# One VectorE copy for the attention sums, and a later place for the transposes and down products of expert pairs

## The diff under test

The two halves of `pAV` now leave PSUM in one VectorE copy of 1024 columns to the new SBUF tile `av_rd`. The log, which ScalarE took out of PSUM before, is taken in `FM` from SBUF, in place, directly ahead of the exponential, with a drain between. The semaphore `s_fl` is gone; the first `AV` of the next block waits for the copy alone. In `main_order` the item `T` is placed 9.0 instead of 5.0 after `now`, and the first `D` of the pair 12.5 instead of 7.0, in the estimated microseconds of that function.

```diff
@@ main_order
                 r = q // 2
-                wait = [[now, ("GC", r)], [now + 5.0, ("T", r)], [now, ("TC", r)],
-                        [now + 7.0, ("D", q - 1)], [now, ("D", q)]]
+                wait = [[now, ("GC", r)], [now + 9.0, ("T", r)], [now, ("TC", r)],
+                        [now + 12.5, ("D", q - 1)], [now, ("D", q)]]
@@ buffers
-        rd = sbuf("rd", [128, 512], F32, l1)
-        av_sb = sbuf("av_sb", [128, 512], F32, l1)
+        av_rd = sbuf("av_rd", [128, 1024], F32, l1)
+        av_sb, rd = av_rd[:, 0:512], av_rd[:, 512:1024]
@@ m_pe, first AV of a block
                             else:
-                                tn.wait_ge(s_fl, p * 4 + js)
                                 tn.wait_ge(s_fc, p * 4 + js)
@@ m_act
-                    elif kind == "AV" and ent[3] == 4 * ent[2] + 3:
-                        p, js, kt = ent[1:]
-                        s.wait_ge(s_av, sc_no(p, js, kt) + 1)
-                        if p + js > 0:
-                            s.wait_ge(s_fn, p * 4 + js)
-                        tables.use(s, "natural_log_exp_and_others")
-                        s.activation(rd[:], pAV[:, 512:1024], ACT.Ln).then_inc(s_fl, 1)
                     elif kind == "FM":
                         p, js = ent[1:]
-                        s.wait_ge(s_fl, p * 4 + js + 1)
+                        s.wait_ge(s_fc, p * 4 + js + 1)
                         tables.use(s, "natural_log_exp_and_others")
-                        s.activation(rd[:], rd[:], ACT.Exp, scale=-1.0).then_inc(s_fe, 1)
+                        s.activation(rd, rd, ACT.Ln)
+                        s.drain()
+                        tables.use(s, "natural_log_exp_and_others")
+                        s.activation(rd, rd, ACT.Exp, scale=-1.0).then_inc(s_fe, 1)
@@ m_dve
-                        v.tensor_copy(av_sb[:], pAV[:, 0:512]).then_inc(s_fc, 1)
+                        v.tensor_copy(av_rd[:], pAV[:]).then_inc(s_fc, 1)
@@ m_dve, FM
-                        v.tensor_mul(attnout[:, c0:c0 + 512], av_sb[:], rd[:]
+                        v.tensor_mul(attnout[:, c0:c0 + 512], av_sb, rd
                                      ).then_inc(s_fn, 1)
```

More of the change, by code:

```diff
@@ L1555, in build_core_program @@
         s_nl = sem("s_nl")
-        s_fl = sem("s_fl")
         s_fc = sem("s_fc")
```

## What the kernel has to compute

```python
# layer 1, attention (16 heads of 64)
q = _l2norm(heads(Wq, bq)); k = _l2norm(heads(Wk, bk)); v = heads(Wv, bv)
scores = clip(einsum('bhqd,bhkd->bhqk', q, k) * SCALE, -5, 5)
scores = where(causal, -10000.0, scores)
attn = softmax(scores / TEMP, axis=-1)
out = einsum('bhqk,bhkd->bhqd', attn, v)
s = (out @ Wo.T + bo) * 0.5
# layer 1, 16 experts of 64 slots each, F = 2048
gate = gelu(einsum('besd,edf->besf', slots, Wg) + bg)
up = einsum('besd,edf->besf', slots, Wu) + bu
eout = einsum('besf,efo->beso', gate * up, Wd) + bd
g = silu(einsum('bns,bso->bno', combine, eout))
x = x + s * g
```

## Baseline

| what | value |
|---|---|
| median time of 3 runs | 3090.23 us (3089.29 to 3106.0) |
| the profiled execution: its own time | 3094.01 us |
| span of its slowest core (core 5) | 3092.4 us |
| spans of the 8 cores | 3016.8 to 3092.4 us |
| mean granted TensorE clock of core 5 | 0.917 |
| TensorE busy, whole span | 2569.3 us, 83% |
| VectorE busy | 1029.2 us, 33% |
| ScalarE busy | 978.3 us, 32% |
| share of the last-ending chain: TensorE, DMA, ScalarE, VectorE | 58%, 22%, 6%, 5% |
| first and last start of a weighted sum (`AV`) | 2171.1 and 2969.5 us |

### Profiler output for the unedited kernel

One profiled execution on the slowest core, in us unless ns is written; L12 is line 12 of the kernel. 1 busy time (PEld: TensorE's weight loads), 2 busy tenths in 40 slices (PEclk: granted clock), 3 DMA queues, 4 the chain that ended last, 5 costly groups with the idle time before them and its releaser, 6 DMA issues.

```text
span 3092.4 us, 48230 instructions; the slowest of 8 cores (3016.8 to 3092.4 us)
## 1 busy us (share of the span) xinstructions
PE 2569.3 (83%) x18275; PEld 1531.6 (50%) x18275; DVE 1029.2 (33%) x1411; ACT 978.3 (32%) x1250; POOL 554.1 (18%) x747
## 2 busy tenths in 40 slices
PE   2989689989899799998978788888776877777888
PEld 2764467756677577766655454333222322222333
DVE  4660112222224243211467342323333333232225
ACT  2112111111111111111254433223666665566322
POOL 0001112212122122211333111111111111111110
PEclk9999899999899899999998898998898888888988
DMA  9785958898898898455787999999999989899998
GB/s 212 140 145 163 195 120 150 162 198 154 141 161 174 149 180 154 83 44 110 220 266 216 145 156 167 178 170 178 179 174 169 176 163 175 142 175 174 177 193 276
DMA packets 148896, 518.16 MB, mean 168 GB/s; under 512 B 36111, under 2 KB 38575, under 8 KB 139074
## 3 DMA queue, kind: packets, MB, share of 16 engines
q0 software_dynamic: 101696, 370.62, 70.9%
q1 hardware_dynamic: 42514, 128.21, 12.9%
q10 hardware_dynamic: 4464, 16.25, 1.9%
HBM read 1149.16 MB, written 100.67 MB: 404 GB/s over the span
## 4 chain that ended last, share of the span: by engine, by line
PE 58%; DMA 22%; ACT 6%; issue 5%; DVE 5%; DVEq 1%; ACTq 1%; POOL 1%; another core or an unknown queue 1%; SPq 0%; POOLq 0%
PE pG L900 10%; DMA w_e<-wpk,gidx 10%; PE pY L928 10%; PE pU L900 10%; DMA ring<-w_in 4%; PE m_pa L1769 4%; PE m_pgu L1844 3%; PE m_pe L1876 2%; PE m_pav L1813 2%; PE m_pa L1790 2%; PE m_pa L1688 2%; ACT zoneB L1958 2%; PE pY L972 2%; PE m_pa L1717 2%; PE m_pav L1818 2%
## 5 line engine op out<-in xcount | busy, mean ns | idle before, releaser
L928 PE MATMUL pY<-w_e,hb 128*128 128x512 bf16 x1984 | 479.2, 385 | 63.6 <-DVE yt L1241 35.6
L1226 DVE TENSOR_TENSOR hb<-sl,pU 128x512 bf16<-128x512 bf16 x248 | 170.4, 687 | 919.8 <-PE pU L900 746.5
L1022 ACT ACTIVATE sl<-pG 128x512 bf16<-128x512 f32 x248 | 147.8, 596 | 1001.6 <-PE pG L900 772.5
L900 PE MATMUL pG<-xT,w_e 128*128 128x256 bf16 x2944 | 376.0, 284 | 91.1 <-DMA w_e<-wpk,gidx 90.1
L900 PEld LDWEIGHTS pG<-xT,w_e 128*128 128x128 bf16 x2944 | 296.6, 102 | 175.1 <-issue 101.5
L900 PE MATMUL pU<-xT,w_e 128*128 128x256 bf16 x2944 | 359.2, 276 | 0.0
L1958 ACT ACTIVATE zoneB<-m_pa 128x1024 bf16<-128x1024 f32 (+1 forms) x320 | 275.8, 900 | 231.3 <-PE m_pa L1790 227.1
L1326 POOL DMA_INDIRECT w_e<-wpk,gidx x184 | 183.8, 999 | 815.7 <-PE pY L928 714.0
L928 PEld LDWEIGHTS pY<-w_e,hb 128*128 128x128 bf16 x1984 | 194.7, 99 | 255.7 <-issue 80.2
L900 PEld LDWEIGHTS pU<-xT,w_e 128*128 128x128 bf16 x2944 | 292.6, 99 | 38.4
L1626 POOL DMA_DIRECT2D ring<-w_in x342 | 181.4, 542 | 663.0 <-PE m_pe L1876 318.7
(11 more groups left out here) (283 smaller groups left out, 2822.5 us busy)
## 6 DMA issues: line engine op xcount, KB each, us to landing
ring<-w_in POOLq DMA_DIRECT2D x342, 512.0 KB, 12.8
w1p_d<-w_in POOLq DMA_DIRECT2D x42, 512.0 KB
ring<-w1p_d POOLq DMA_DIRECT2D x42, 512.0 KB, 6.4
w_e<-x_in SPq DMA_DIRECT2D x24, 512.0 KB, 17.1
w_e<-wps POOLq DMA_DIRECT2D x8, 1536.0 KB
ys_d<-yt SPq DMA_DIRECT2D x23, 512.0 KB
ys_d<-yt ACTq DMA_DIRECT2D x23, 512.0 KB
s_d<-yt SPq DMA_DIRECT2D x16, 512.0 KB
```

What stands on the lines that cost most here:

```text
L900: ins = tn.matmul(pb[st % 2][:, i2 * TT:(i2 + 1) * TT], w_e[:, a:a + 128], rhs, start=(k == 0), stop=(k == NCH - 1))
L928: ins = tn.matmul(pY[tt][:, nn * 512:(nn + 1) * 512], hb[g % 3][:, k2 * TT + tt * 128: k2 * TT + tt * 128 + 128], w_e[:, a:a + 512], start ...
L1226: v.tensor_mul(hb[g % 3][:], sl[g % 2][:], pU[st % 2][:]).then_inc(s_hm, 1)
```

## A guess before measuring

TensorE's queue, 75 to 85% busy, was taken to set the time in causal attention. The terms 18 + 4 + 6 gave 28 us, less 4 us for the weight stream: 24 us off, 3066 us, range 3035 to 3096.

## Measured

The kernel now needs 0.7% more time.

The change makes the kernel slower: 3125.8 us as the median of nine runs beside 3101.9 us for the kernel before. In some executions of either kernel the cores of a die run at a lower clock; without those the ratio is 1.007, 95% interval 1.0048 to 1.0093, which is about 21 us. The prediction had 3066 us.

A forecast was written before the change was run, and what follows sets the result against it.

The forecast's parts named there:

- 18 us off for the later places: Causal attention: waits for gated product (15.7 us) and transposed copy (8.6 us), 24.3 us together, mostly hidden, 18 us off.
- 4 us off for the copy: Block ends in attention: log wait falls from 25 to about 12 us, others grow about 9, net 4 us off.
- 6 us off for ScalarE: Next block's exponentials in attention: ScalarE no longer waits for the last sum; 6 of the scores' 66.4 us wait go.
- 0.53 us for each block's end: Copy out of PSUM: 687 ns becomes 1221 ns, added at each of 31 boundaries, up to 16.5 us.
- the clock only as a possible help: Granted clock of 0.86: fewer gaps may raise it a little; weight stream at 0.92 takes 4 us off the gain.
- its strongest rival: Later down products hold ring buffers, about 2 us lost in some 21 pairs, copies exposed: 3105 us; slower given 0.10.

## Review

### Why the prediction was wrong

The prediction said 24 us faster; the kernel became about 21 us slower (ratio 1.007, interval 1.0048 to 1.0093). The main cause is the way in which the attention sums leave PSUM. The one copy with the log moved behind it, without the later places, took 1.0102 of the time before and made layer 1 26.4 us longer (mean of the eight cores, 1363.6 to 1390.0 us). The later places alone took 1.0046 and made it 11.1 us longer. Both together made it 20.8 us longer, less than the sum of the two. The copy costs in either order: put on top of the later places it adds 9.7 us (1374.7 to 1384.4 us). Below, the stretch with scores is that from the first to the last score tile, 794.5 us in the kernel before, and the prediction's terms were 18 us off for the later places, 4 us off for the copy and 6 us off for ScalarE.

**The longer copy at a block's end.** The prediction added 0.53 us for each block's end and expected the waits of the next weighted sum to come out 4 us lower, since the log's wait goes. Both sizes were right. The copy went from 687 to 1222 ns, a typical wait from 1.41 to 1.95 us, and the waits of the weighted sums in the stretch with scores from 37.3 to 34.3 us with the one copy alone. The step that failed is to end the count there. What stands behind the copy in VectorE's queue is late too: the down products' wait for the transposed copy rose from 13.0 to 16.7 us. Reading the left half of the sums twice, with the log left where it was, made the stretch with scores 13.1 us longer (794.5 to 807.6 us) and the kernel 1.004 of the time before (1.000 to 1.008). About half of these 13.1 us (6.1) is busy time of TensorE at a lower clock.

The Trainium skill ("VectorE: DVE Perf Modes", section "The TRN2 errata — SBUF-src ops pay a fixed extra latency per instruction") gives a VectorE operation from PSUM to SBUF as 120 cycles plus the number of columns divided by the factor of its performance mode, at 0.96 GHz. By that page, with a factor of 1, the copy goes from an estimated 658 to 1192 ns; this trace agrees within 5% (687 and 1222 ns), and on the difference almost exactly (534 and 535 ns).

**The relief of ScalarE.** The prediction said that ScalarE no longer waits at the block's end, that its own work stays the same, and took 6 us off for earlier exponentials. This term had the wrong sign. The log did not vanish; it moved from a block's end, where it ran beside the copy, into a chain of log, exponential, the product with 1/sum and whatever VectorE has behind that product. In the trace with the one copy alone that chain starts as before, and what stands behind the log is 0.69 us later: the wait for the norms' maximum is 2.52 instead of 1.82 us at such places (the norms are those of the next head pair's queries and keys). The scores' wait for the exponentials rose from 78.7 to 85.1 us. With the log left out of its new place the stretch with scores fell from 818.7 to 799.2 us, and both waits were back at their old size. This also takes 19.3 us of work from ScalarE, so how much is due to the place and how much to the work is not told apart by that run; of the 24.2 us by which the one copy lengthened that stretch, the two runs leave 11 to 19.5 us for the moved log and 4.7 to 13.1 us for the longer read.

**TensorE's clock.** The prediction saw the clock only as a possible help. With the one copy alone, about half of the 24.2 us that the stretch with scores lost is not waiting: TensorE is busy 628.4 instead of 616.8 us for the same matmuls, at a mean granted clock of 0.849 instead of 0.861 of full speed. At the place compared, the pairs of matmuls fall from 0.41 to 0.64 us, the lower of the two levels (1.2 and 2.4 GHz), soon after the gap of 2.52 us, and keep their speed in the kernel before after the gap of 1.82 us. But with the log left out the gap is 1.82 us too and they fall to 0.64 us one weighted sum later, so this place does not show that the length of one gap decides.

**The later transposes and down products.** The prediction took 18 us off for waits that would be hidden. The waits did go (28.7 to 6.4 us with the later places alone), but layer 1 became 11.1 us longer. The prediction named the stream of weights in its strongest rival, and took it for covered because TensorE scarcely waited for weights. That is the second step that failed: a wait of 3 us, and a DMA share of 0.92 in one stretch of 100 us, said little on how much room the stream had. At the start of the stretch with scores the kernel issued 63 buffers in 200 us at a DMA share of 1.00, 3.17 us for each; the 244 buffers of the stretch took 744 us of busy DMA engines (3.05 us each), at the slowest pace 773 us, of the 791 us there were. With the expert loads made half as large, from bf16 copies, the same placement took 23.0 us off layer 1 (1339.2 to 1316.2 us), so the stream turned a gain into a loss: 34 us lie between the two signs.

That 23.0 us is near the predicted 18 by luck, and the predicted gain itself failed as a third step. It was to come in the stretch with scores, by hiding waits there. Even with the light loads that stretch became 14.2 us longer with the work that moved into it (790.1 to 804.3 us): the waits for the gated product and its copy fell from 28.5 to 6.4 us, and those for the exponentials rose from 78.8 to 99.6 us. The gain lay ahead of it, 34.9 us with the work that moved out, in a stretch that the prediction did not look at, where the same two waits fell from 37.3 to 8.4 us and the clock rose from 0.915 to 0.937.

The Trainium skill ("HBM Reference", section "Specifications (TRN2)") gives about 358 GB/s for each core when both cores of an HBM domain stream. Of the 63 buffers, 55 were read as 1.05 MB of fp32 weights and 8 as 0.52 MB of bf16 copies, 61.9 MB in all, so by that page they take an estimated 173 us; the trace has 200 us, which is 309 GB/s, 14% below that share.

**What the prediction did not look for.** It read the new constants as a shift of two items. In the function that makes the order they also keep the next gate and up products waiting, and two of those, one transpose and four down products, with 16 buffers of weights, moved out of the stretch ahead of the attention. That stretch became 32 us shorter and the stretch with scores 38 us longer. 16 buffers are 48 to 51 us of stream (2.99 to 3.17 us each), put into the part that had 18 to 47 us to spare. With the later places used only inside the attention, so that nothing moved across, the wait for weights there was 9.2 instead of 23.9 us. Even then the kernel took 1.0039 of the time before (1.0014 to 1.0064): the hidden waits came back as waits for exponentials (78.7 to 100.3 us), and the part after the last score tile was 4.5 us longer. That the expert work, at its old place in front of the scores, had given ScalarE time to catch up would explain the first; no run tests it.

**Why the parts do not add up.** With the one copy in place, the later places take 5.6 us off (1390.0 to 1384.4 us in layer 1) instead of adding 11.1. These are single traces, the cores of each differ by some 20 us, and the intervals of the whole kernels overlap (1.0048 to 1.0155 and 1.0048 to 1.0093), so a gain is not shown, only that the two losses do not add up. That the stretch with scores, already 24 us longer, gives the stream the room that the placement wants is an argument that fits them, and was not tested by itself. The 4.5 us after the last score tile come with a lower clock (0.873 instead of 0.899, 3.1 us more busy time); why it was lower was not tested either.

### What to carry to other kernels

Before moving an item in a static order, count how many weight buffers each stretch of the program must receive and multiply by the time that one buffer takes at a DMA share of 1.00; a stretch that is within a few per cent of that product had no room here, though TensorE scarcely waited for weights. A wait that is hidden in front of one engine can come back in front of another: add up all waits of the stretch, not the one aimed at. An operation moved off the path still stands ahead of what comes behind it in its own queue, and of what waits for its result in another: follow the chain to the next thing that frees a buffer for TensorE, and price each such place. Test two edits separately, since here the larger loss hid in the edit that made the waits it aimed at smaller.

### What the runs showed of the hardware that was not expected

Small delays cost twice. With the one copy alone, 12.6 us more without work in the stretch with scores came with 11.6 us of additional busy time of TensorE for the same matmuls, at a granted clock of 0.849 instead of 0.861; with the left half of the sums read twice it was 7.0 and 6.1 us, at 0.851. The expert loads from bf16 copies instead of fp32 weights with a cast took the DMA share in that stretch from 0.94 to 0.49 at the same number of buffers, while the stretch itself changed by 4 us only (794.5 to 790.1): in the kernel before, a stream at a share of 0.94 was just not yet in TensorE's way there.
